# Second expert layer of a four-layer kernel: other scatter target, other stationary operand, weight copies on ScalarE

**Profile.** The page is one execution under the profiler, slowest core; times in us unless marked ns, Lnnn a source line. Parts: engine busy times, 40 slices in busy tenths (PEclk is TensorE's granted clock), DMA queues, the critical chain, the costliest instruction groups (busy, mean ns, idle before and its releaser), DMA issues. The chain is left out here.

```text
span 639.1 us, 9267 instructions
## 1 busy us (share of the span) xinstructions
PE 528.7 (83%) x2737; PEld 335.7 (53%) x2737; DVE 379.0 (59%) x960; ACT 263.5 (41%) x605; POOL 342.9 (54%) x322
## 2 busy tenths in 40 slices
PE   1998789889599998870997999665899999999990
PEld 1543334344365666650545777564656666656550
DVE  5795688876467121135686999566755454544541
ACT  2679211201122444400896888401344444434430
POOL 3000897551114576544673999440338887777761
PEclk9999899999979999995997999775599999999995
DMA  7000200000098232240005981022145554544447
GB/s 252 6 1 1 75 0 2 1 0 1 0 256 230 84 96 90 76 148 1 1 2 171 292 284 53 2 97 65 44 100 85 82 85 82 78 81 82 75 59 216
DMA packets 46152, 53.57 MB, mean 84 GB/s; under 512 B 8296, under 2 KB 37752, under 8 KB 46104
## 3 DMA queue, kind: packets, MB, share of 16 engines
q1 hardware_dynamic: 29576, 30.89, 15.6%
q0 software_dynamic: 11232, 18.84, 15.4%
q10 hardware_dynamic: 5296, 3.24, 1.8%
HBM read 37.90 MB, written 15.05 MB: 83 GB/s over the span
## 5 line engine op out<-in xcount | busy, mean ns | idle before, releaser
L1760 POOL DMA_INDIRECT moe_sums_dram<-shared_gate_up,slot_row x47 | 76.3, 1624 | 33.8 <-ACT shared_gate_up L1829 29.3
L2077 PE MATMUL banks<-moe_gate_up,slot_x_turned 128*128 (+1 forms) x188 | 89.9, 601 | 0.0
L1752 POOL DMA_INDIRECT slot_x<-moe_rows_dram,slot_row x47 | 46.5, 989 | 40.8 <-DVE slot_row L1945 26.8
L1974 DVE TENSOR_SCALAR slot_gate<-banks 128x256 f32<-128x256 f32 x47 | 20.0, 425 | 73.7 <-PE banks L2077 73.7
L590 PE MATMUL banks<-scaled_x,g_masked 128*128 128x512 f32 x112 | 57.6, 622 | 6.9 <-DVE banks L715 6.7
L2488 POOL TENSOR_TENSOR w_qkv_raw<-probs,shared_gate_up 128x768 f16<-128x768 f32 x32 | 52.5, 1646 | 9.6 <-ACT shared_gate_up L2505 9.4
L1811 ACT ACTIVATE slot_sigmoid<-slot_gate 128x256 f32<-128x256 f32 x47 | 19.6, 417 | 88.1 <-DVE slot_gate L1974 88.1
L715 DVE TENSOR_TENSOR banks<-banks,target_factors 128x512 f32<-128x512 f32 x60 | 41.5, 692 | 19.1 <-PE banks L590 18.9
L2095 PE MATMUL banks<-moe_down,slot_hidden_turned 128*128 (+1 forms) x188 | 48.5, 380 | 1.4 <-ACT slot_hidden_turned L1817 1.4
L2095 PEld LDWEIGHTS banks<-moe_down,slot_hidden_turned 128*128 128x128 f32 x188 | 35.6, 190 | 25.9 <-issue 23.4
L2077 PEld LDWEIGHTS banks<-moe_gate_up,slot_x_turned 128*128 128x128 f32 x188 | 35.8, 193 | 25.3 <-issue 23.2
(11 more groups left out here) (332 smaller groups left out, 1329.7 us busy)
## 6 DMA issues: line engine op xcount, KB each, us to landing
moe_gate_up<-moe_gate_up_dram SPq DMA_DIRECT2D x16, 512.0 KB, 3.9
moe_down<-moe_down_dram SPq DMA_DIRECT2D x16, 256.0 KB, 5.1
moe_gate_up<-moe_gate_up_dram SPq DMA_DIRECT2D x11, 256.0 KB
moe_rows_dram<-normed_x SPq DMA_DIRECT2D x2, 1024.0 KB, 5.0
moe_down<-moe_down_dram SPq DMA_DIRECT2D x8, 176.0 KB
w_in_raw<-w_in_dram SPq DMA_DIRECT2D x2, 672.0 KB, 6.4
moe_sums_dram<-zero_rows SPq DMA_DIRECT2D x1, 1152.0 KB
residual<-x_dram SPq DMA_DIRECT2D x4, 256.0 KB, 4.2
```

What stands on the lines that cost most here:

```text
L1752: pool.indirect_dma_start(xg[:, j % 6, :], None, rows, bass.IndirectOffsetOnAxis(ap=slot_row[:, j:j + 1], axis=0)).then_inc(s_xg[j % 6], 16)
L1760: pool.indirect_dma_start(sums_dram[j % 2], bass.IndirectOffsetOnAxis(ap=slot_row[:, j:j + 1], axis=0), y[:, j % 4, :], None, compute_op=A ...
L2077: m = pe.matmul(out.rearrange("p (c f) -> p c f", f=P), xgt[:, j % 3, k, :], w_gu[:, bass.ds(4 * e, 4), k, :], start=False, stop=k == KT - 1)
```

**Starting point.**

- time, median of 3 runs: 639.48 us (637.15 to 640.46)
- the profiled execution's own time: 640.98 us
- its span: 639.1 us
- mean granted TensorE clock: 0.926 of full
- busy: TensorE / VectorE / ScalarE / GpSimd: 528.7 / 379.0 / 263.5 / 342.9 us
- busy within 500 to 600 us, in the loop over the tiles, same order: 96.88 / 51.01 / 42.85 / 77.92 us
- highest DMA rate in any of the 40 slices of the span: 292 GB/s
- first gate and up product of the loop / last one's end: 462.91 us / about 618.1 us
- last scaled row tile (L1829) written: 623.8 us

**Computes.**

```python
def _L1_ffn_ref(hidden_states, router_weight, router_bias, gate_up_proj, gate_up_proj_bias, down_proj, down_proj_bias):
    ALPHA, LIMIT, TOP_K, (E, D) = 1.702, 7.0, 4, (16, 256)
    x = hidden_states.reshape(-1, hdim)                     # 1024 x 256
    logits = x @ router_weight.T + router_bias
    top_val, top_idx = jax.lax.top_k(logits, TOP_K)
    top_val = jax.nn.softmax(top_val, axis=-1)
    router_scores = jnp.zeros_like(logits).at[jnp.arange(T)[:, None], top_idx].set(top_val)
    gate_up = jnp.einsum('th,ehd->etd', x, gate_up_proj) + gate_up_proj_bias[:, None, :]
    gate, up = gate_up[..., ::2], gate_up[..., 1::2]
    gate = jnp.minimum(gate, LIMIT)
    up = jnp.clip(up, -LIMIT, LIMIT)
    glu = gate * jax.nn.sigmoid(gate * ALPHA)
    out = jnp.einsum('etd,edh->eth', (up + 1.0) * glu, down_proj) + down_proj_bias[:, None, :]
    return (out * router_scores.T[:, :, None]).sum(axis=0).reshape(batch, seq, hdim)
x = x + _L1_ffn_ref(_layernorm(x), ...)
```

**Change tried.** Instead of adding each result row to a sum in DRAM, the kernel writes it to a place of its own, (token, choice), loads all four parts of every token at the end and adds them. The gate and up weights become the stationary operand (128 x 128 blocks), so the hidden values come out turned already. The bias is no longer a product: VectorE adds it per partition. For the 31 tiles of dynamic owner ScalarE copies the owner's gate and up weights to one of four fixed buffers. The down-bias products and the residual are put elsewhere in the order. `...` stands for left-out lines.

```diff
-    sums_dram = [nc.dram_tensor(f"moe1_sums{p}_dram", (ROWS_KEPT, DIM), ...) for p in range(2)]
+    parts_dram = nc.dram_tensor("moe1_parts_dram", (TOP * TOKENS + ALL_TILES * P, DIM), F32, ...)
...
+        w_own = [room.rearrange("p (u c k f) -> p u c k f", u=2, c=4, k=KT)[:, u] for room in own_rooms for u in range(2)]
...
+        def load_parts(eng, p):
+            for j in range(ALL_TILES - 4, ALL_TILES):
+                eng.wait_ge(s_put[j % 4], put_done(j))
+            for i in range(p, TILES, 2):
+                n = TOP * P
+                eng.dma_start(last[:, i, :, :].rearrange("p k d -> p (k d)"),
+                              parts_dram[n * i:n * i + n, :].rearrange("(p k) c -> p (k c)", k=TOP)
+                              ).then_inc(s_last[i], 16)
...
             # gpsimd
+                for i in range(0, TILES, 2):
+                    ...
+                    pool.tensor_tensor(at_tile[:, c, :], at_plain[:, c, :], bc(mark[:, c], 2, ALL_TILES),
+                                       ALU.mult).then_inc(s_hot_p, 1)
...
                 def scatter(j):
                     pool.wait_ge(s_y, j + 1)
-                    if j >= 2:
-                        pool.wait_ge(s_add[j % 2], added(j - 2))
-                    pool.indirect_dma_start(sums_dram[j % 2], bass.IndirectOffsetOnAxis(ap=slot_row[:, j:j + 1], axis=0),
-                                            y[:, j % 4, :], None, compute_op=ALU.add).then_inc(s_add[j % 2], 16)
+                    pool.indirect_dma_start(parts_dram, bass.IndirectOffsetOnAxis(ap=put_row[:, j:j + 1], axis=0),
+                                            y[:, j % 4, :], None).then_inc(s_put[j % 4], 16)
...
             # scalar
-                def save_hidden(j):
-                    ...
-                    act.activation(hid_t[:, j % 2]..., bank[4 + j % 2][:, 0:DIM], ACT.Copy).then_inc(s_ht, 1)
+                def own_weights(j):
+                    o = j - EXPERT_TILES
+                    e = act.value_load(owner_i[0:1, o:o + 1], min_val=0, max_val=E - 1)
+                    if o >= OWN:
+                        act.wait_ge(s_gu, j - OWN + 1)
+                    act.activation(w_own[j % OWN], w_gu[:, bass.ds(4 * e, 4), :, :], ACT.Copy).then_inc(s_own[j % OWN], 1)
...
                 for j in range(ALL_TILES + 2):
-                    if j >= 2:
-                        save_hidden(j - 2)
+                    if EXPERT_TILES <= j + 3 < ALL_TILES:
+                        ...
+                        own_weights(j + 3)
                     if j < ALL_TILES:
                         sigmoid(j)
...
             # vector, plan of the slots
-                dve.scalar_tensor_tensor(slot_row[:], slots, float(TOKENS), empty[:], ALU.add, ALU.add).then_inc(s_row, 1)
+                ...    # seven small operations one after the other
+                dve.tensor_scalar(get_row[:], whole[:], ROUNDER, None, ALU.subtract).then_inc(s_row, 1)
+                dve.tensor_copy(put_row[:], place[:]).then_inc(s_row, 1)
...
             # vector, loop
-                    dve.tensor_scalar(gate[:, j % 2], halves[:, :, 0, :], LIMIT, None, ALU.min).then_inc(s_gate, 1)
-                    dve.tensor_scalar(up[:, j % 2], halves[:, :, 1, :], LIMIT + 1.0, 1.0 - LIMIT, ALU.min,
-                                      ALU.max).then_inc(s_up, 1)
+                    for b in range(2):
+                        dve.tensor_scalar(gate[:, j % 2, b, :], blocks[:, b, 0, :], bias_of[:, b, 0, j:j + 1], LIMIT,
+                                          ALU.add, ALU.min).then_inc(s_gate, 1)
+                    for b in range(2):
+                        dve.tensor_scalar(up[:, j % 2, b, :], blocks[:, b, 1, :], clip_of[:, b, 0, j:j + 1],
+                                          clip_of[:, b, 1, j:j + 1], ALU.min, ALU.max).then_inc(s_up, 1)
...
-                    dve.tensor_tensor(hid[:, j % 3], up[:, j % 2], glu[:, j % 2], ALU.mult).then_inc(s_hid, 1)
-                for j in range(4):
-                    ...
-                    dve.tensor_tensor(x[:, 2 * j:2 * j + 2, :], last[0][:, 2 * j:2 * j + 2, :],
-                                      last[1][:, 2 * j:2 * j + 2, :], ALU.add).then_inc(s_final, 1)
+                    for b in range(2):
+                        dve.scalar_tensor_tensor(hid[:, j % 3, b, :], up[:, j % 2, b, :], bias_of[:, b, 1, j:j + 1],
+                                                 glu[:, j % 2, b, :], ALU.add, ALU.mult).then_inc(s_hid, 1)
+                for i in range(TILES):
+                    dve.wait_ge(s_last[i], 16)
+                    ...    # three additions: 512, 256 and 256 columns, the last one into x
...
             # tensor
                     e = owners[j]
                     pe.wait_ge(s_xgt, j + 1)
...
-                    pe.matmul(out, bias_hot[:, j:j + 1].broadcast_to([PARTS, P]), bias16[:], start=True, stop=False)
-                    for k in range(KT):
-                        m = pe.matmul(out.rearrange("p (c f) -> p c f", f=P), xgt[:, j % 3, k, :],
-                                      w_gu[:, bass.ds(4 * e, 4), k, :], start=False, stop=k == KT - 1)
+                    for c in range(4):
+                        for k in range(KT):
+                            weights = w_gu[:, 4 * e + c, k, :] if j < EXPERT_TILES else w_own[j % OWN][:, c, k, :]
+                            m = pe.matmul(bank[2 + j % 2][:, P * c:P * c + P], weights, xgt[:, j % 3, k, :],
+                                          start=k == 0, stop=k == KT - 1, skip_group_check=True)
                     m.then_inc(s_gu, 1)
-                def turn_hidden(j):
-                    ...
...
-                turn(1)
-                pe.wait_ge(s_bias, 4)
+                pe.wait_ge(s_x, 4)
+                turn(1)
                 for j in range(ALL_TILES + 2):
-                    if j >= 2:
-                        turn_hidden(j - 2)
                     if j < ALL_TILES:
                         gate_up(j)
```

More of the change, by code:

```diff
@@ L913 @@
 L0_ROW = DIM + L0_EXPERTS
-PARTS = 80
 class SlotConsts:
@@ L937, in __init__ @@
         self.flip = kit.sb("expert_flip", [P, L1_EXPERTS])
-        self.token = kit.sb("token_marks", [P, TILES])
+        self.mark1_i = kit.sb("choice_marks_int", [P, L1_TOP * TILES], I32)
+        self.mark1 = kit.sb("choice_marks", [P, L1_TOP * TILES])
+        self.unused1_i = kit.sb("empty_slot_places_int", [P, ALL_TILES], I32)
+        self.unused1 = kit.sb("empty_slot_places", [P, ALL_TILES])
         self.mark = kit.sb("token_and_choice_marks", [P, L0_TOP * TILES])
@@ L954, in pool @@
         pool.wait_ge(self.s_iota, 6)
+        for h in range(2):
+            n = L1_TOP * TILES // 2
+            pool.iota(self.mark1_i[:, n * h:n * h + n], [[P * L1_TOP, TILES // 2], [1, L1_TOP]],
+                      (-L1_TOP * TOKENS // 2, 1)[h], L1_TOP).then_inc(self.s_iota, 1)
+        pool.iota(self.unused1_i[:], [[P, ALL_TILES]], L1_TOP * TOKENS // 2, 1).then_inc(self.s_iota, 1)
         pool.memset(self.ones[:], 1.0).then_inc(self.s_ones, 1)
@@ L982, in vector @@
                           ALU.add).then_inc(done, 1)
+        dve.wait_ge(self.s_iota, 9)
+        dve.tensor_copy(self.mark1[:], self.mark1_i[:]).then_inc(done, 1)
+        dve.tensor_copy(self.unused1[:], self.unused1_i[:]).then_inc(done, 1)
         self.made = 15
@@ L1589, in moe_sparse @@
     E, TOP = L1_EXPERTS, L1_TOP
+    OWN = 4
     x, xn, bank, ident = G["x"], G["norm"][-1], G["bank"], G["ident"]
@@ L1592, in moe_sparse @@
     rows = nc.dram_tensor("moe1_rows_dram", (ROWS_KEPT, ROW), F32, kind="Internal").ap()
-    sums_dram = [nc.dram_tensor(f"moe1_sums{p}_dram", (ROWS_KEPT, DIM), F32, kind="Internal").ap() for p in range(2)]
+    parts_dram = nc.dram_tensor("moe1_parts_dram", (TOP * TOKENS + ALL_TILES * P, DIM), F32, kind="Internal").ap()
     by_tile = lambda ap: ap.rearrange("(t p) c -> p t c", p=P)
@@ L1609, in moe_sparse @@
         score_t = kit.sb("moe1_scores_turned", [E, TOKENS])
-        lane, lane32, col, before, ones, ones_row = C.lane, C.lane32, C.col, C.before, C.ones, C.ones_row
-        fractions, tile_keys, bars, flip, token = C.fractions, C.tile_keys, C.bars, C.flip, C.token
+        lane, col, before, ones, ones_row = C.lane, C.col, C.before, C.ones, C.ones_row
+        fractions, tile_keys, bars, flip, mark = C.fractions, C.tile_keys, C.bars, C.flip, C.mark1
         more_at = kit.sb("more_tiles_compared", [P, E, 7])
@@ L1628, in moe_sparse @@
         at_tile = kit.sb("token_at_tile", [P, TILES * TOP, ALL_TILES], F16)
-        empty = kit.sb("empty_slot_lane", [P, ALL_TILES])
-        slot_row = kit.sb("slot_row", [P, ALL_TILES], mybir.dt.int32)
+        empty = kit.sb("empty_slot_place", [P, ALL_TILES])
+        above_zero = kit.sb("upper_marks", [P, ALL_TILES])
+        place = kit.sb("slot_place", [P, ALL_TILES])
+        whole = kit.sb("slot_place_rounded", [P, ALL_TILES])
+        get_row = kit.sb("get_row", [P, ALL_TILES], mybir.dt.int32)
```

(148 more changed lines are left out.)

52 lines of the change are left out of this document (11 added, 41 removed).

**Predicted.** TensorE was taken to set the loop's pace, 2.80 us a tile, taken as 2.95 with the other engines close. Loop -17, ahead +1.5, drain -1, last scatter -1.7, final loads +11.5 gave -7: 632.5 us, range 622 to 648.

**After the run.** About level: a run takes 0.44% less time than it did.

The changed kernel took 636.32 us (median of 11 runs, 634.12 to 638.17) against 639.49 us for the kernel before. The ratio is 0.9956, with a 95% interval of 0.9942 to 0.9971. That is 3.2 us less, where 7 were forecast.

The account below looks back on a forecast made before the run.

Parts of the forecast that it names:

- the loop: The 47 tiles of the last layer's loop: 2.95 us a tile against a mean of 3.31, 17 us less.
- the end: After the loop: drain 1 us shorter, last scatter about 1.7 us shorter, loading 4.2 MB 11 to 12 us more.
- The TensorE tile: TensorE's work per loop tile: 2.80 us without bias product and hidden-value turning, weight loads hidden behind 128-column passes.
- The strongest way to slower: Gate and up weight loads not hidden: 0.15 us a pass, tile 3.5 us, about 658 us; chance of slower 0.25.
- the other engines could follow: In the loop, per tile: GpSimd about 2.6 us, ScalarE near 2.4, VectorE near 2.5, all close to 2.8.
- Ahead of the loop: Before the loop: the longer plan of the slots and the residual before the second turning cost some 1.5 us.

**Why the prediction was wrong.**

The direction was right and the measured 636.3 us lies in the range. The gain was 3.2 us where 7 were forecast. The term that failed above all is the loop; the end was mis-sized too, the other way.

**The loop, forecast at 17 us, gave 11.8: wrong, and the main cause.** The prediction took 2.95 us a tile, from a TensorE tile of 2.80 us and the busy times of the other engines, and it was 3.08. No engine was too busy. The step that failed is that it weighed only how long each engine works on a tile, and put the wait for the tile's gathered rows at nothing. With eight buffers for these rows in place of six, the tiles started 2.87 us apart from tile 3 on and the changed kernel took 627.6 us, 8.8 less. The kernel before, given the same, took 634.9, only 4.8 less.

The rows of a tile are gathered only once a buffer is free: behind the scatter of the tile six before it, two tiles ahead of their own turning. From the end of that earlier tile's down products it is 0.8 us until ScalarE has written its result, 0.28 to the scatter, 0.99 for it, 0.30 to the gather, and from the gather's start 2.9 us (median, up to 3.6) until the rows have landed: 5.2 us in all. The kernel before needed 5.7, since its scatter took 1.63. But the two tiles that had to cover this shrank from 6.5 us to 5.7, so the slack shrank from 0.8 us to 0.5. Where nothing is late, 3.6 us were left in the kernel before from the start of a gather to the turning, and 3.4 in the changed one. A gather that lands later than the median could use that up. The prediction had the sign before it: a mean tile of 3.31 us (3.34 from start to start) against an undisturbed one of 3.24. It gave no reason for the difference.

**A second cost, not foreseen, rides on the first, and it is the larger part.** For a tile of dynamic owner TensorE's sequencer reads the owner into a register between the turning and the products. Where the read was held up behind a turning, the first product behind it started 0.9 to 1.1 us after the rows had landed, in both kernels. In the kernel before the turning of the hidden values lay in between, and that first product was due 0.44 us behind the turning; in the changed kernel it is due 0.22 us behind it. Rows and read together need some 2.9 + 1.0 = 3.9 us from the start of the gather, and 3.4 + 0.2 = 3.6 were there. In the kernel before it was 2.8 + 1.0 = 3.8 us, and 4.0 were there. That comparison is an estimate from medians of the two traces; no run puts the removed piece back by itself. The products of 17 of the 31 dynamic tiles started late behind the turning, by up to 0.7 us and 7.3 us in sum, against 5 tiles and 2.2 us in the kernel before. With only the read moved behind the products the kernel took 631.1 us, 5.2 less. The waits didn't name this cause; they named a VectorE instruction of another tile.

**The TensorE tile, forecast at 2.80 us, took 2.87: nearly right.** Without the bias product and the turning of the hidden values, it is 1.79 + 0.86 + 0.22. The 16 short passes took 0.112 us each with their weight loads, against a forecast of 0.107. The strongest way to slower that was named, loads that don't hide behind 128 columns at 0.15 us a pass, didn't happen. The trace agrees with the Trainium skill, "TensorE: Matmul & The Clock Gate", section "Step-by-step: what each phase is for": the next weights load while the present product runs.

**That the other engines could follow: right.** Of 90 us in the undisturbed loop with eight buffers, VectorE was busy 72.4, ScalarE 65.2 and GpSimd 60.3. With ScalarE's weight copies left out the kernel took 636.7 us, no less than with them. The plain write was needed: with the adding scatter and its shorter end put back, beside eight buffers, the kernel took 634.5 us instead of 627.6. There GpSimd set 3.24 us a tile, 1.64 us of scatter, 1.00 of gather and two gaps of 0.3.

**Ahead of the loop, forecast at +1.5 us: +1.2, right.**

**The end, forecast at +8.8 us in sum (-1, -1.7 and +11.5): +5.7, over-estimated.** From the start of the last gate and up products to the last result written it was 7.4 us and is 6.1, so the drain is 1.3 us shorter, near the forecast. From there to the loads it was 6.05 us and is 2.8, so the plain scatter saved 3.3 us and not 1.7. From the issue of the loads to the end it was 9.3 us and is 19.5, so +10.2 where 11.5 were forecast. The mechanism was another, too. The forecast sized this term by loads at 292 GB/s, which was the highest mean over a slice of 16 us in the kernel before; the loads ran at 382 to 431. The chain to the end was VectorE's three additions for each token tile, 12.3 us. With one addition in place of three, leaving out the rest of the sum, the kernel took 633.1 us, 3.2 less; then the loads set the end.

The errors partly cancelled: the loop gave 5.2 us less than forecast, the end cost 3.1 less. With eight buffers in both kernels the change was worth 7.3 us. That this is close to the forecast of 7 is luck in part: in the profiled executions the loop then gives 15.8 us and the end costs 6.8, where 17 and 8.8 were forecast.

**What to carry to other kernels.**

Before you shorten a stage that runs on a ring of buffers, work out how long a refill takes from the moment its buffer comes free, and compare it with the tiles of lead times the new, shorter tile. Count also what has to happen between the landing and the first use, and what covers it. Here two tiles of 3.24 us just covered the refill and the register read, and two of 2.87 didn't, though the refill itself had become 0.6 us shorter; two more buffers were worth more than the whole change. A mean pitch a little above the undisturbed one was that wait beginning. Place a sequencer's register reads where it runs ahead, behind a batch of products and not behind a wait.

**What the runs showed of the hardware.**

- Sixteen passes of 128 columns in f32, each with its own load of 128 x 128 weights, took 1.79 us at a granted clock of 1.00; four passes of 512 took 1.72. Loading four times as often cost 4%.
- The final loads, 512 KB each in rows of 4 KB on two queues, moved 4.2 MB. DMA traffic in each of 40 equal slices of 610 to 636.2 us of the changed kernel:

```profile
GB/s 144 81 0 0 144 56 150 50 94 106 0 63 125 325 413 413 382 413 413 431 413 419 419 419 425 400 369 407 364 386 206 0 11 349 41 0 0 134 266 0
```

  They ran at 382 to 431 GB/s until the first part of the output was stored at 624.6 us, and the traffic stayed at 364 or more for another 5 us with the stores among the loads. The Trainium skill, "DMA: Bandwidth & Descriptors", section "Where 436 GB/s comes from", sets a fabric ceiling of 435 GB/s, with which the trace agrees, and says that about 358 binds between HBM and SBUF; here, with one core at work, the measurement is above that, and it decides.
- A register read on TensorE's sequencer was free while the sequencer was ahead: with eight buffers the products started 0.22 us behind the turning from tile 3 on. Where it came right behind a wait for rows, it added 0.1 to 0.7 us to these 0.22, and the products started 1.0 to 1.1 us after the rows had landed.
- An indirect scatter of 128 rows of 1 KB held GpSimd for 0.99 us when it only wrote and for 1.62 to 1.64 us when it added to the rows in DRAM.
